# Attention scores: four float32r products stacked on 128 rows, in place of eight bf16 products in two passes

### Which function is being tuned?

```python
qkv = normed @ W_qkv.T
q, k, v = jnp.split(qkv, 3, axis=-1)
q, k, v = (to_heads(q), to_heads(k), to_heads(v))
gate = jax.nn.sigmoid(to_heads(x @ W_gate.T + b_gate))
scores = jnp.einsum('bhid,bhjd->bhij', q, k) * D ** (-0.5)
attn = jax.nn.softmax(scores, axis=-1)
out = jnp.einsum('bhij,bhid->bhjd', attn, v) * gate
```

### Which lines change?

q and k are each split into two parts in place of three: a copy rounds the value to float32r (`hi`), and the rest `lo` is the float32 difference. The four products of the two parts of q and k are stacked on the 128 rows, so that a score tile takes one pass over 862 columns (one column of zeros is added) of 4-byte elements in place of two passes over 861 columns of 2-byte elements. ScalarE makes the upper parts and GpSimd the lower parts (VectorE in the prologue); the middle parts on ScalarE and the two differences ahead of them (on VectorE, and for one k on GpSimd) are gone. SyncE issues as many copies as before, in the order upper q, upper k, lower q, lower k. The routing masks now lie in `hi` and `lo`. The diff is cut: declarations of semaphores and lines of the prologue and epilogue are left out.

```diff
@@ -52,11 +53,6 @@
 STEPS = 2 * T
 
 
-PARTS = [((0, 0), (0, 2)), ((0, 1), (1, 2)), ((1, 0), (2, 0)), ((1, 1), (2, 1))]
-
-
-
-
 NEXT_JOBS = {(2, 0): ["A4"], (3, 1): ["A5"], (4, 3): ["A6"], (6, 0): ["A7"], (8, 0): ["A8"], (8, 2): ["A9"],
              (9, 0): ["q0"], (9, 2): ["k0"], (11, 0): ["v0"], (11, 2): ["A1"], (12, 0): ["A2"], (13, 1): ["A3"]}
 OWN_JOBS = {(0, 2): ["q1"], (1, 0): ["k1"], (6, 2): ["g0"], (7, 0): ["g1"], (7, 2): ["v1"]}
...
@@ -186,11 +182,11 @@
         uT = sb("uT", [KP, NU])
         nT = sb("nT", [KP, NU])
 
-        qparts = sb("qparts", [128, 3, NU], BF16)
-        kparts = sb("kparts", [128, 3, NU], BF16)
         rest = {k: sb(f"rest_{k}", [128, NU]) for k in "qk"}
-        qs = [sb(f"qs{g}", [128, HQ, 2, NU], BF16) for g in range(2)]
-        ks = [sb(f"ks{g}", [128, HQ, 2, NU], BF16) for g in range(2)]
+        hi = {k: sb(f"hi_{k}", [128, NU + 1], F32R) for k in "qk"}
+        lo = {k: sb(f"lo_{k}", [128, NU + 1]) for k in "qk"}
+        qs = [sb(f"qs{g}", [128, HQ, NU], F32R) for g in range(2)]
+        ks = [sb(f"ks{g}", [128, HQ, NU + 1], F32R) for g in range(2)]
         v = [sb(f"v{g}", [P, T, HQ * DH]) for g in range(2)]
         gate = [sb(f"gate{g}", [128, NU]) for g in range(2)]
         e_flat = sb("e_flat", [128, 2 * HQ * NU])
...
@@ -221,7 +217,8 @@
         w_tok = sb("w_tok", [P, T])
 
 
-        less = [(qparts, kparts)[t // 3][0:P, t % 3, :] for t in range(T - 1)] + [sb("less_last", [P, NU], BF16)[:, :]]
+        less = [(hi["q"], lo["q"], hi["k"], lo["k"])[t // 2][0:P, :].bitcast(BF16)[:, (t % 2) * (NU + 1):(t % 2) * (NU + 1) + NU]
+                for t in range(T)]
         above_cnt = sb("above_cnt", [P, T])
         cand = sb("cand", [P, T])
         edge = sb("edge", [P, 2])
...
@@ -358,12 +349,10 @@
                     self.eng.sem_clear(self.sem)
                     self.n = 0
 
-        def rests(eng, k, turn):
-
-            parts, top_ready, rest_ready = {"q": (qparts, q_top_ready, q_rest_ready),
-                                            "k": (kparts, k_top_ready, k_rest_ready)}[k]
-            eng.wait_ge(top_ready, turn + 1)
-            eng.tensor_tensor(rest[k][:, :], rest[k][:, :], parts[:, 0, :], ALU.subtract).then_inc(rest_ready, 1)
+        def low_part(eng, k, turn):
+
+            eng.wait_ge(hi_ready[k], turn + 1)
+            eng.tensor_tensor(lo[k][:, 0:NU], rest[k][:, :], hi[k][:, 0:NU].bitcast(F32), ALU.subtract).then_inc(lo_ready[k], 1)
 
         def run(eng, iteration, prologue, epilogue):
 
...
@@ -448,26 +437,24 @@
             load_w(wh[D:D + 1, :], one(p["L0_ffn_b1"]))
             assert count == [NTW, NW], count
 
-            def place(g, side, h, r):
-
-                parts, dst = ((qparts, qs[g]), (kparts, ks[g]))[side]
-                i, j = PARTS[r][0][side], PARTS[r][1][side]
-                src = parts[DH * h:DH * h + DH, i:j + 1:max(j - i, 1), :] if j > i else \
-                    parts[DH * h:DH * h + DH, i:i + 1, :].to_broadcast([DH, 2, NU])
-                load(dst[DH * r:DH * r + DH, h, :, :], src, placed[h])
+            def word(a):
+                return a.bitcast(F32)
+
+            def place(g, name, h, part, rows_):
+
+                dst = {"q": qs, "k": ks}[name][g]
+                for r in rows_:
+                    load(word(dst[DH * r:DH * r + DH, h, 0:NU]), word(part[name][DH * h:DH * h + DH, 0:NU]), placed[h])
 
             def place_quad(g, turn):
 
-
-                for ready, side, r in ((q_top_ready, 0, 0), (k_top_ready, 1, 2), (q_mid_ready, 0, 1), (k_mid_ready, 1, 3)):
-                    sp.wait_ge(ready, turn + 1)
+                for part, ready, rows_q, rows_k in ((hi, hi_ready, (0, 1), (0, 2)), (lo, lo_ready, (2, 3), (1, 3))):
+                    sp.wait_ge(ready["q"], turn + 1)
                     for h in range(HQ):
-                        place(g, side, h, r)
-                sp.wait_ge(q_parts_ready, turn + 1)
-                sp.wait_ge(k_parts_ready, turn + 1)
-                for h in range(HQ):
-                    for side, r in ((0, 2), (0, 3), (1, 0), (1, 1)):
-                        place(g, side, h, r)
+                        place(g, "q", h, part, rows_q)
+                    sp.wait_ge(ready["k"], turn + 1)
+                    for h in range(HQ):
+                        place(g, "k", h, part, rows_k)
 
             def place_text(b):
                 sp.wait_ge(text_ready, b + 1)
...
@@ -520,6 +507,8 @@
                 pool.sem_inc(count)
             for tile in (wp1, wp2, wqkv, wgate, wroute, wh):
                 step(pool.memset(tile[D:KP, :], 0.0))
+            for g in range(2):
+                step(pool.memset(ks[g][:, :, NU:NU + 1].bitcast(F32), 0.0))
             step(pool.memset(ident[:, :], 0.0))
             step(pool.memset(before[:, :], 1.0))
             step(pool.memset(images[:, :], 1.0))
...
@@ -600,15 +589,6 @@
                 pool.tensor_tensor(h_all[:, b, :, :], h_all[:, b, :, :],
                                    bf_rep[0:P, :].unsqueeze(1).to_broadcast([P, T, D]), ALU.add).then_inc(hub_ready, 1)
 
-            def low_part(parts, k, mid_ready, parts_ready, turn):
-
-                pool.wait_ge(mid_ready, turn + 1)
-                pool.tensor_tensor(parts[:, 2, :], rest[k][:, :], parts[:, 1, :], ALU.subtract).then_inc(parts_ready, 1)
-
-            def low_parts(turn):
-                low_part(qparts, "q", q_mid_ready, q_parts_ready, turn)
-                low_part(kparts, "k", k_mid_ready, k_parts_ready, turn)
-
             def make_base(b):
 
                 pool.wait_ge(w_ready, b + 1)
...
@@ -673,8 +652,8 @@
                     make_base(b - 1)
                 if nxt:
                     sum_text(b + 1)
-                low_part(qparts, "q", q_mid_ready, q_parts_ready, 2 * b + 1)
-                low_part(kparts, "k", k_mid_ready, k_parts_ready, 2 * b + 1)
+                low_part(pool, "q", 2 * b + 1)
+                low_part(pool, "k", 2 * b + 1)
                 if nxt:
                     finish_norm("y", b + 1, y2, PI, y_normed)
                     patch_scales(b + 2)
...
@@ -688,9 +667,8 @@
                     find_edge(b - 1)
                 if nxt:
                     make_hub(b + 1)
-                    low_part(qparts, "q", q_mid_ready, q_parts_ready, 2 * b + 2)
-                    rests(pool, "k", 2 * b + 2)
-                    low_part(kparts, "k", k_mid_ready, k_parts_ready, 2 * b + 2)
+                    low_part(pool, "q", 2 * b + 2)
+                    low_part(pool, "k", 2 * b + 2)
                     gather(b + 2, range(0, NS // 2))
                 if prev:
                     finish(body, b, b - 1, 0)
...
@@ -825,18 +803,10 @@
                     wait(act, gelu_ready, 2 * b)
                 j.drain(copy(rest[k][:, :], j.tile[:, 0:NU]))
 
-            def top_part(body, b, k, g):
+            def high_part(body, b, k, g):
 
                 Job(body, f"{k}{g}", b).wait_drained(act)
-                parts, ready = {"q": (qparts, q_top_ready), "k": (kparts, k_top_ready)}[k]
-                copy(parts[:, 0, :], rest[k][:, :]).then_inc(ready, 1)
-
-            def mid_part(k, turn):
-
-                parts, rest_ready, ready = {"q": (qparts, q_rest_ready, q_mid_ready),
-                                            "k": (kparts, k_rest_ready, k_mid_ready)}[k]
-                act.wait_ge(rest_ready, turn + 1)
-                copy(parts[:, 1, :], rest[k][:, :]).then_inc(ready, 1)
+                copy(hi[k][:, 0:NU], rest[k][:, :]).then_inc(hi_ready[k], 1)
 
             def evict_values(body, b, g):
 
...
@@ -934,14 +902,11 @@
                         if at == (0, 2):
                             evict_query_key(body, b, "q", 1, 2 * b + 1)
                         if at == (0, 3):
-                            top_part(body, b, "q", 1)
+                            high_part(body, b, "q", 1)
                         if at == (1, 0):
                             evict_query_key(body, b, "k", 1, 2 * b + 1)
-                            top_part(body, b, "k", 1)
-                        if at == (2, 1):
-                            mid_part("q", 2 * b + 1)
-                        if at == (2, 2):
-                            mid_part("k", 2 * b + 1)
+                        if at == (1, 1):
+                            high_part(body, b, "k", 1)
                         if at == (6, 2):
                             gates(body, b, 0)
                         if at == (7, 0):
...
@@ -964,22 +929,21 @@
                                 evict(body, "A9", b, nT[0:D, :], D, P)
                             if at == (9, 0):
                                 evict_query_key(body, b, "q", 0, 2 * b + 2)
+                            if at == (9, 1):
+                                high_part(body, b, "q", 0)
                             if at == (9, 2):
                                 evict_query_key(body, b, "k", 0, 2 * b + 2)
-                                top_part(body, b, "q", 0)
```

(37 more changed lines are left out.)

### What did one profiled run look like?

How to read it: one execution, slowest core, us unless ns; L and a number is a source line. 1 busy time by engine, 2 the same in 40 slices (tenths; PEclk the granted TensorE clock), 3 DMA queues, 4 the chain that set the end, 5 groups by cost and what they waited for, 6 DMA issues and landing times.

```text
span 1209.0 us, 18605 instructions
## 1 busy us (share of the span) xinstructions
PE 925.8 (77%) x5720; PEld 534.2 (44%) x5720; DVE 858.5 (71%) x2094; ACT 719.5 (60%) x1308; POOL 556.3 (46%) x556
## 2 busy tenths in 40 slices
PE   1455798988779895888779895888779895988763
PEld 1333354544445453544445453544445453544332
DVE  5223887889569974889569974889559974877824
ACT  4143768666557675666557675576557675666510
POOL 2745723573168515673168514674068614250220
PEclk9857999999989998999989998999989998999955
DMA  2105413440143213330143212440143212430000
GB/s 38 33 6 137 99 29 84 95 91 1 45 99 93 53 29 80 89 90 0 44 106 80 58 29 71 97 90 0 44 98 87 59 25 72 96 89 1 14 8 21
DMA packets 73301, 71.92 MB, mean 59 GB/s; under 512 B 44075, under 2 KB 65048, under 8 KB 73240
## 3 DMA queue, kind: packets, MB, share of 16 engines
q1 hardware_dynamic: 68344, 68.23, 23.8%
q0 software_dynamic: 4896, 3.05, 1.7%
HBM read 9.65 MB, written 4.97 MB: 12 GB/s over the span
## 4 chain that ended last, share of the span: by engine, by line
PE 26%; DVE 21%; POOL 20%; issue 19%; SPq 6%; ACT 4%; DMA 2%; DVEq 1%; POOLq 0%; ACTq 0%
DVE negmax L1074 12%; PE slot L1542 9%; POOL rows_flat L552 7%; SPq L397 6%; PE o_acc L1555 5%; PE slot L1439 4%; PE slot L1432 3%; ACT e_flat L858 3%; POOL rows_flat L563 2%; POOL qparts L606 2%; DVE qparts L1143 2%; PE slot L1426 2%; PE slot L1590 2%; DMA ks<-kparts 1%; DVE s_txt L1086 1%
## 5 line engine op out<-in xcount | busy, mean ns | idle before, releaser
L1074 DVE TENSOR_REDUCE negmax<-slot 123x1 f32<-123x861 f32 x448 | 467.2, 1048 | 204.6 <-PE slot L1542 185.9
L858 ACT ACTIVATE e_flat<-slot,negmax 123x861 f32<-123x861 f32 x448 | 437.0, 976 | 289.0 <-DVE negmax L1074 286.2
L1542 PE MATMUL slot<-ks,qs 128*123 128x512 bf16 (+1 forms) x1792 | 415.4, 361 | 141.2 <-ACT e_flat L858 125.2
L1542 PEld LDWEIGHTS slot<-ks,qs 128*123 128x123 bf16 x1792 | 224.1, 139 | 325.2 <-ACT e_flat L858 196.6
L1555 PE MATMUL o_acc<-e_flat,vs 123*32 123x349 f32 (+1 forms) x1792 | 188.8, 538 | 5.5 <-DVE vs L1102 4.8
L552 POOL DMA_INDIRECT rows_flat<-in_L_txt_tables,ids_now x153 | 158.3, 1035 | 62.7 <-issue 62.7
L631 POOL PARTITION_ALL_REDUCE edge<-edge x8 | 3.0, 377 | 225.3 <-issue 225.3
L1555 PEld LDWEIGHTS o_acc<-e_flat,vs 123*32 123x32 f32 x1792 | 47.7, 110 | 109.6 <-issue 97.0
L858 ACT ACTIVATION_READ_ACCUMULATOR e_flat<-slot,negmax 123x1 f32 x448 | 87.1, 194 | 0.0
L715 ACT ACTIVATE kparts<-rest_k 128x861 bf16<-128x861 f32 x32 | 29.4, 920 | 70.9 <-POOL rest_k L366 68.7
L1432 PE MATMUL slot<-nT,wqkv 96*128 96x349 f32 (+1 forms) x128 | 56.5, 568 | 16.4 <-ACT e_flat L858 15.4
(11 more groups left out here) (217 smaller groups left out, 1382.7 us busy)
## 6 DMA issues: line engine op xcount, KB each, us to landing
qs<-qparts SPq DMA_DIRECT2D x256, 107.6 KB
ks<-kparts SPq DMA_DIRECT2D x256, 107.6 KB
patches<-in_x SPq DMA_DIRECT2D x120, 49.0 KB
out<-o_c SPq DMA_DIRECT2D x16, 196.0 KB
rows_flat<-in_L_txt_tables,ids_now POOLq DMA_INDIRECT x153
out<-o_c SPq DMA_DIRECT2D x8, 215.2 KB
e_flat<-in_L_attn_W_qkv SPq DMA_DIRECT2D x1, 192.0 KB
h_all<-text SPq DMA_DIRECT2D x8, 19.2 KB
```

Of the source, the lines that this page charges most:

```text
L858: j.drain(act.activation(e[:, s % 2, h, :, :], j.tile[0:P, 0:NU].rearrange("p (t q) -> p t q", t=T), ACT.Exp, bias=negmax[:, s % 2, h:h + ...
L1074: dve.tensor_reduce(out=negmax[:, s % 2, h:h + 1], in_=j.tile[0:P, 0:NU], axis=AX.X, op=ALU.max, negate=True).then_inc(negmax_ready, 1)
L1542: ins = pe.matmul(j.tile[0:P, a:z], qs[g][:, h, r, t * P:(t + 1) * P], ks[g][:, h, r, a:z], start=(r == 0), stop=(r == 1))
```

### How fast was the old version?

| what | value |
| --- | --- |
| time, median of 3 (lowest to highest) | 1224.69 us (1212.27 to 1225.1) |
| span of the profiled execution, first to last instruction | 1209.0 us (its time as a run is not listed apart) |
| TensorE matmul busy | 925.8 us, 77% |
| VectorE busy | 858.5 us, 71% |
| ScalarE busy | 719.5 us, 60% |
| GpSimd busy | 556.3 us, 46% |
| mean granted TensorE clock | 0.926 of full speed |
| score matmuls, busy | 415.4 us in 1792 instructions |

### What did the forecast say?

No engine fills an iteration; three PSUM slots in fixed order couple them, and VectorE becomes the limit after the change. 1224.7 - 48 (stall) - 50 (single pass) is about 1126 us, range 1070 to 1185 in 8 cases of 10.

### Did it help?

Change in run time: -3.0%.

The changed kernel takes 1185.28 us (median; 1173.92 to 1187.01) against 1221.72 us before: ratio 0.9697, 95% interval 0.9637 to 0.9758. It is faster by 36 us, where the sum saved 98, and lies just above the range, by 0.3 us. The profiled execution took 1186.94 us with a span of 1185.2 us. The execution profiled before had a span of 1209.0 us, near the shortest of that kernel's times, so the traces show less than the 36 us between the two kernels.

The account below looks back on a forecast made before the run.

Parts of the forecast that it names:

- The wait goes: ScalarE's copy of k's middle part, between two exponentials, no longer waits for GpSimd: 68.7 us over six middle iterations.
- About 20 us of it come back: GpSimd's lower parts, the copies behind them and masks waiting for group 1's copies take back about 20 us, leaving 48.
- A score tile's pass takes half: On TensorE, float32r streams one pass at the bf16 rate: 0.37 us a score tile, half of 0.74.
- The rival: Float32r streams like plain float32: 0.72 us more a tile, about 1380 us in all; any slower outcome was given 0.09.
- 50 of the 166 us lie on the path: Of 166 us TensorE time saved over 448 score tiles, most is off the path; 50 us counted, VectorE becoming the limit.
- middle case: Score tiles stay at the present 0.74 us, so only the stall is saved: about 1175 us; no chance given.

### Why was the prediction wrong in size?

The main cause of the measured gain is the stall alone. Before the change ScalarE stood still for some 11 us in step 11 of six images, waiting for GpSimd's difference of k, and TensorE and VectorE stopped with it. The prediction took 48 us for the stall, some 69 less about 20 that later waits would take back, and 50 us for the single float32r pass. With that one subtraction moved to VectorE and the bf16 products left as they were, the kernel took 1187.4 us, ratio 0.977 (0.971 to 0.983), of the 0.970 (0.964 to 0.976) of the whole change. With the float32r pass kept and the wait of ScalarE put back, it took 1219.4 us against 1217.5, ratio 0.9995 (0.9955 to 1.0035). So the stall is worth some 30 us and the single pass nothing that can be measured.

- **The wait goes: right.** Step 11 of a middle image fell from 19.6 to 7.4 us, 12.2 x 6 = 73 us; 68.7 were forecast from ScalarE's idle time.
- **About 20 us of it come back: mis-sized, and the place was wrong.** With the stall alone removed step 11 fell by 11.6 us, 70 over six images, and 30 were left of the time, so some 40 came back. The prediction looked for it at the copies ahead of the next image's first scores and at the masks; step 0 did grow by 1.3 us. But steps 12 and 13, right behind the removed wait, grew by 5.0. VectorE's two operations on the ties (tokens tied at the edge of the selection), which the stall had kept away from GpSimd's subtractions, now met them and took 1.00 and 2.04 us; TensorE waited 2.98 us, and ran the next step at a granted clock of 0.57, its 28 embedding products in 5.49 us in place of 2.96. With the ties moved two score tiles later, and no work added or taken away, the kernel took 1154.4 us, ratio 0.944 (0.936 to 0.952), 31 us less than the changed kernel. This part comes with the stall and not with the pass: with the stall alone removed and bf16 kept, steps 12 and 13 grew by 5.2 us.
- **A score tile's pass takes half: right.** Where the clock is at its upper level, the chain of waits has it at 0.39 us, against 0.37 forecast and 0.74 for the two bf16 passes. The rival, that float32r streams like plain float32 (1.46 us), fell.

```profile
577.96 0.39 PE slot L1498 x2
578.34 1.59 PE o_acc L1511 x16
```

- **50 of the 166 us lie on the path: this step failed; it is 0.** The sum took the rest of TensorE's work, and of VectorE's, as fixed. It is not. With fewer score columns to stream the granted clock fell from 0.926 to 0.832, and TensorE's other products took 73 us more (attention products 538 to 635 ns). Set against the bf16 kernel without the stall, the single pass shortens an image by 2.4 us outside steps 2 to 6 and lengthens it by 4.1 in them. Against the kernel before, steps 2 to 6 grew by 3.9 us. Of these, 1.7 fall on step 4, which in one middle image ran at 0.62 in place of 1.00, with TensorE busy for 12.63 of its 13.60 us. Another 2.3 fall on steps 3 and 5, whose clock in that image was 1.00 and 0.96: VectorE's operations took longer beside GpSimd's, a subtraction 2.45 in place of 0.63 us and two masks 3.00 in place of 1.89. The forecast had no place for either.

  With every score product issued twice the clock was 0.938, steps 2 to 6 took 44.7 in place of 48.9 us, and the time was 1185.2 us, that of the changed kernel: the added passes of 448 tiles cost nothing. In that run both the clock was up and VectorE's operations were short, so how much each is worth, and whether the fallen clock brings the meetings with GpSimd about by shifting the engines against each other, is not shown. With the wait of ScalarE put back, or with the ties moved, three middle images have none of these VectorE operations lengthened, though two of the steps in each ran below 1.00, the lower at 0.66 to 0.80; their steps 2 to 6 took 44.2 to 45.9 us, against 45.0 before. This points to the meetings more than to the clock, without showing it. The Trainium skill, on the page "TensorE: Matmul & The Clock Gate", section "What's actually happening", says that the throttled state is the default and that activity releases it. The trace agrees in step 4: its clock was 0.62 behind a step 3 with TensorE busy for 6.23 of 9.77 us, and 1.00 with the products issued twice.
- **Near by luck.** The prediction had a middle case, about 1175 us if only the stall is saved, and the measured time is close to it. Its reason was another: that a score tile's pass would still take 0.74 us, where it took 0.39.
- **What stays open** is how much the single pass could bring with the clock held up and VectorE's operations kept away from GpSimd's. Issuing the products twice in steps 2 to 6 only gave 1174.6 us, ratio 0.964 (0.957 to 0.971): the right direction, with an interval that overlaps that of the changed kernel.

### What carries over to other kernels?

Work taken from TensorE where it already waits between products can lower its clock, and then its other products take longer: price the saving with them at the lower clock in the stretches where the engine would idle, and look at the granted clock by step, not only at its mean. Before a longer step is put down to the clock, see whether its clock was low at all: two of the steps that grew here ran at 1.00 and 0.96, with VectorE full. When a stall goes, look at the next step behind it first: what the stall kept apart (here VectorE's small operations and GpSimd's long ones) now meets, and moving the small ones by two tiles was worth nearly as much as the change (31 and 36 us). Undo each half of a change alone: here one half brought 30 of the 36 us by itself, and the other nothing that can be measured.

### What did the runs show of the hardware?

Two things were not expected. Twice the score products on TensorE, 448 passes more, left the time at 1185.2 us, with the clock at 0.938 in place of 0.832. And VectorE's comparison of 7 elements a row took 2.04 us in the median of eight (0.22 before the change) when GpSimd's subtraction of 861 elements ran beside them, the one ending at 603.82 us and the other at 603.79; with the ties moved it took 0.22 us in one middle image. A VectorE subtraction on 448 elements a row took 2.45 us beside another of GpSimd's (0.63 before). The Trainium skill, on the page "SBUF — State Buffer", section "Who interferes with whom", says that VectorE and GpSimd share a pair of ports as an exclusive lock. The trace agrees in that the comparison ends as GpSimd's subtraction does; that it was this lock which held it, no run here shows.
